# Three split float32r products in place of full float32 products, in a local attention and in a last tanh layer

## What was changed

In `local_attention` the product with `G` is done for two tiles at a time, 256 columns, and both it and the value product take split operands: each operand is a float32r high part and a float32r rest, and three products (high by high, high by low, low by high) replace one full float32 product. The value product gets a 274th column, of zeros. ScalarE copies the pair's transpose out twice, 128x512 each, and GpSimd forms the rest. The ring of transposes has three pairs in place of four tiles, scores and all that follows them come one step later, and on GpSimd the mask row of a tile (`add_row`) stands before the pair's difference (`low_xT`). In the last tanh stage the product is split in the same way; there VectorE forms the rest, reading PSUM. The `t6` stage is as it was.

```diff
@@ tanh_ffn
+        split = out is not None
+        PARTS = ((0, 0), (0, 1), (1, 0)) if split else ((0, 0),)
-                    for c in range(HC):
-                        last = nc.tensor.matmul(psY[i % len(psY)][:, 0:HID], xT[:, i % RING, c, :], wc[:, c, :], start=(c == 0), stop=(c == HC - 1))
+                    steps = [(a, b, c) for a, b in PARTS for c in range(HC)]
+                    for n, (a, b, c) in enumerate(steps):
+                        last = nc.tensor.matmul(psY[i % len(psY)][:, 0:HID], xT[:, i % RING, a, c, :], wc[:, b, c, :],
+                                                start=(n == 0), stop=(n == len(steps) - 1))
...
+                if split:
+                    act.wait_ge(wc_loaded, 16)
+                    nc.scalar.copy(wc[:, 0], wc_raw[:]).then_inc(wc_high, 1)
...
+                def low_xT(i):
+                    dve.wait_ge(xT_high, i + 1)
+                    high, low = (xT[:, i % RING, part].rearrange("p c t -> p (c t)") for part in range(2))
+                    nc.vector.tensor_tensor(low, psT[i % len(psT)][:, 0:HID], high.bitcast(F32), ALU.subtract).then_inc(xT_ready, 1)
...
+                if split:
+                    dve.wait_ge(wc_high, 1)
+                    nc.vector.tensor_tensor(wc[:, 1], wc_raw[:], wc[:, 0].bitcast(F32), ALU.subtract).then_inc(wc_ready, 1)
+                    for i in range(AHEAD):
+                        low_xT(i)
                 for i in range(NT + 4):
                     if i < NT:
                         add_bias(i)
+                    if split and i + AHEAD < NT:
+                        low_xT(i + AHEAD)
@@ local_attention, TensorE
+                def project_z(p):
+                    pe.wait_ge(xT_low, p + 1)
+                    if p == 0:
+                        pe.wait_ge(w_split, 1)
+                    if p >= 1:
+                        pe.wait_ge(z_ready, p)
+                    for e in range(HC):
+                        for n, (a, b, c) in enumerate((a, b, c) for a, b in PARTS for c in range(HC)):
+                            last = nc.tensor.matmul(ps_z[:, e * 2 * P:(e + 1) * 2 * P], G[:, a, c, e * P:(e + 1) * P], xnT_parts[:, p % RING, b, c],
+                                                    start=(n == 0), stop=(n == HC * len(PARTS) - 1))
+                    last.then_inc(z_done, 1)
...
+                    for n, (a, b, c) in enumerate((a, b, c) for a, b in PARTS for c in range(HC)):
+                        last = nc.tensor.matmul(ps_v[:, 0:EVEN], xnT_parts[:, i // 2 % RING, a, c, own_half(i)], wv_parts[:, b, c],
+                                                start=(n == 0), stop=(n == HC * len(PARTS) - 1))
...
-                for i in range(NT + 5):
-                    if 5 <= i:
-                        weigh(i - 5)
-                    if 4 <= i < NT + 4:
-                        turn_p(i - 4)
+                for i in range(NT + 6):
+                    if 6 <= i:
+                        weigh(i - 6)
+                    if 5 <= i < NT + 5:
+                        turn_p(i - 5)
+                    if 3 <= i < NT + 3:
+                        scores(i - 3)
+                    if i % 2 == 0 and i < NT:
+                        turn_x(i // 2)
+                    if i % 2 == 0 and 2 <= i < NT + 2:
+                        project_z(i // 2 - 1)
                     if 2 <= i < NT + 2:
-                        scores(i - 2)
-                    if i < NT:
-                        turn_x(i)
-                    if 1 <= i < NT + 1:
-                        project(i - 1)
+                        project_v(i - 2)
@@ ScalarE
+                    nc.scalar.copy(xnT_parts[:, p % RING, 0].rearrange("p c t -> p (c t)"), ps_xT[:])
+                    nc.scalar.copy(xnT[:, p % RING].rearrange("p c t -> p (c t)"), ps_xT[:]).then_inc(xT_ready, 1)
@@ VectorE, once
+                nc.vector.tensor_tensor(G[:, 1].rearrange("p c d -> p (c d)"), ps_z[:], G[:, 0].rearrange("p c d -> p (c d)").bitcast(F32), ALU.subtract
+                                        ).then_inc(w_split, 1)
                 dve.wait_ge(w_ready, 8)
+                c.then(nc.vector.tensor_copy(wv_parts[:, 0], wv[:]))
+                nc.vector.tensor_tensor(wv_parts[:, 1], wv[:], wv_parts[:, 0].bitcast(F32), ALU.subtract).then_inc(w_split, 1)
@@ GpSimd
+                def low_xT(p):
+                    pool.wait_ge(xT_ready, p + 1)
+                    nc.gpsimd.tensor_tensor(xnT_parts[:, p % RING, 1], xnT[:, p % RING], xnT_parts[:, p % RING, 0].bitcast(F32), ALU.subtract
+                                            ).then_inc(xT_low, 1)
...
-                for i in range(NT + 2):
-                    if i < NT:
-                        normalize(i)
-                    if 2 <= i:
-                        add_row(i - 2)
+                normalize(0)
+                normalize(1)
+                for i in range(NT + 3):
+                    if 3 <= i:
+                        add_row(i - 3)
+                    if i % 2 == 0 and i < NT:
+                        low_xT(i // 2)
+                    if i + 2 < NT:
+                        normalize(i + 2)
```

More of the change, by code:

```diff
@@ L163, in ps @@
             return ctx.enter_context(nc.psum_tensor(f"{tag}_{name}", shape, dt))
-        wc = sb("wc", [P, HC, HID])
+        split = out is not None
+        PARTS = ((0, 0), (0, 1), (1, 0)) if split else ((0, 0),)
+        KIND = F32R if split else F32
+        wc = sb("wc", [P, 2 if split else 1, HC, HID], KIND)
+        wc_raw = sb("wc_raw", [P, HC, HID]) if split else wc[:, 0]
         bias_all = sb("bias_all", [P, HID])
-        xT = sb("xT", [P, RING, HC, P])
+        xT = sb("xT", [P, RING, 2 if split else 1, HC, P], KIND)
         pre = sb("pre", [P, 4, HID])
@@ L177, in tanh_ffn @@
         pre_ready, th_ready, x_ready = sem("pre_ready"), sem("th_ready"), sem("x_ready")
+        wc_high, wc_ready, xT_high = sem("wc_high"), sem("wc_ready"), sem("xT_high")
         with nc.Block() as block:
@@ L181, in _ @@
             def _(sp):
-                sp.dma_start(wc[:], R.centred_dram).then_inc(wc_loaded, 16)
+                sp.dma_start(wc_raw[:] if split else wc_raw, R.centred_dram).then_inc(wc_loaded, 16)
                 sp.dma_start(bias_all[:], bias.rearrange("(a d) -> a d", a=1).broadcast_to([P, HID])).then_inc(bias_loaded, 16)
@@ L208, in _ @@
                     turn(i)
-                pe.wait_ge(wc_loaded, 16)
+                if split:
+                    pe.wait_ge(wc_ready, 1)
+                else:
+                    pe.wait_ge(wc_loaded, 16)
                 for i in range(NT):
@@ L220, in copy_xT @@
                         act.wait_ge(psY_ready, i - RING + 1)
-                    nc.scalar.copy(xT[:, i % RING].rearrange("p c t -> p (c t)"), psT[i % len(psT)][:, 0:HID]).then_inc(xT_ready, 1)
+                    nc.scalar.copy(xT[:, i % RING, 0].rearrange("p c t -> p (c t)"), psT[i % len(psT)][:, 0:HID]
+                                   ).then_inc(xT_high if split else xT_ready, 1)
                 def tanh(i):
@@ L2448, in local_attention @@
     WIDE = RAW + E
+    EVEN = WIDE + 1
+    PARTS = ((0, 0), (0, 1), (1, 0))
+    RING = 3
     GROUPS = ((0, TB), (TB, 4 * TB), (4 * TB, NT))
@@ L2461, in local_attention @@
         w = sb("w", [P, 3, HC, HID])
-        G = sb("G", [P, HC, HID])
-        wv = sb("wv", [P, HC, WIDE])
+        G = sb("G", [P, 2, HC, HID], F32R)
+        wv, wv_parts = sb("wv", [P, HC, EVEN]), sb("wv_parts", [P, 2, HC, EVEN], F32R)
         bqk, bz = sb("bqk", [P, 6]), sb("bz", [P, HC])
@@ L2467, in local_attention @@
         xn = sb("xn", [P, 4, HID])
-        xnT = sb("xnT", [P, 4, HC, P])
-        zT = sb("zT", [P, 2, HC, P])
+        xnT, xnT_parts = sb("xnT", [P, RING, HC, 2 * P]), sb("xnT_parts", [P, RING, 2, HC, 2 * P], F32R)
+        zT = sb("zT", [P, 2, HC, 2 * P])
         v = sb("v", [P, 4, WIDE])
@@ L2491, in local_attention, with own_half @@
         ones_ready, cleared, wg_ready = sem("ones_ready"), sem("cleared"), sem("wg_ready")
+        w_split, xT_low = sem("w_split"), sem("xT_low")
         before_ready, centre_ready, L_ready, x_out = sem("before_ready"), sem("centre_ready"), sem("L_ready"), R.x_out
+        def own_half(j):
+            return slice(j % 2 * P, (j % 2 + 1) * P)
         source = A["L0_attn_a_x"]
@@ L2552, in _, with turn_x @@
                 last.then_inc(w_done, 1)
[L2554 to L2557, removed]
+                def turn_x(p):
+                    pe.wait_ge(xn_ready, 2 * p + 2)
+                    if p >= 1:
+                        pe.wait_ge(xT_ready, p)
                     for c in range(HC):
-                        last = nc.tensor.transpose(ps_xT[:, c * P:(c + 1) * P], xn[:, i % 4, c * P:(c + 1) * P], R.ident[:])
+                        for j in range(2):
+                            last = nc.tensor.transpose(ps_xT[:, (2 * c + j) * P:(2 * c + j + 1) * P], xn[:, (2 * p + j) % 4, c * P:(c + 1) * P], R.ident[:])
@@ L2560, in turn_x @@
```

(76 more changed lines are left out.)

## What the kernel has to compute

```python
def _L0_attn_a_ref(x, Wq, bq, Wk, bk, Wv, bv):        # layer 1, HEADS = 16
    xh = x.reshape(batch, HEADS, len_ // HEADS, hidden)
    q = jnp.einsum('bhcd,ed->bhce', xh, Wq) + bq
    k = jnp.einsum('bhcd,ed->bhce', xh, Wk) + bk
    v = jnp.einsum('bhcd,ed->bhce', xh, Wv) + bv
    score = jax.nn.softmax(jnp.einsum('bhce,bhke->bhck', q, k), axis=-1)
    out = jnp.einsum('bhck,bhke->bhce', score, v)
    return out.reshape(batch, len_, hidden)
...
def _L1_ffn_ref(x, weight, aux_weight1, aux_weight2, bias):   # layers 6 and 8
    h = jnp.einsum('btc,cd->btd', x, weight)
    h = jnp.einsum('btc,cd->btd', h, aux_weight1)
    h = jnp.einsum('btc,cd->btd', h, aux_weight2)
    return jnp.tanh(h + bias)
...
x = x + _L0_attn_a_ref(_layernorm(x), ...)
...
x = x + _L1_ffn_ref(_layernorm(x), ...)
```

## Baseline

| stretch of the span, us | PE busy, us | DVE | ACT | POOL | granted clock |
|---|---|---|---|---|---|
| whole, 3761.8 | 3470.2 | 2374.5 | 2133.1 | 1519.0 | 0.968 |
| 20 to 30 (first stage, weights being folded) | 6.14 | 1.87 | 2.74 | 1.63 | 0.50 |
| 100 to 120 (first stage, with the statistics of later tiles) | 18.75 | 17.33 | 6.26 | 8.99 | 1.00 |
| 160 to 180 (first stage, after them) | 20.00 | 13.86 | 7.25 | 9.97 | 1.00 |
| 3720 to 3740 (last stage) | 20.00 | 9.07 | 13.07 | 13.51 | 1.00 |

### One profiled run, no edit

One profiled execution on the slowest core, in us unless ns is written; L12 is line 12 of the kernel. 1 busy time (PEld: TensorE's weight loads), 2 busy tenths in 40 slices (PEclk: granted clock), 3 DMA queues, 4 the chain that ended last, 5 costly groups with the idle time before them and its releaser, 6 DMA issues. The chain is left out here.

```text
span 3761.8 us, 116155 instructions
## 1 busy us (share of the span) xinstructions
PE 3470.2 (92%) x44726; PEld 3097.6 (82%) x44726; DVE 2374.5 (63%) x6500; ACT 2133.1 (57%) x6558; POOL 1519.0 (40%) x2293
## 2 busy tenths in 40 slices
PE   8948999699839999899999999999988999999998
PEld 7838999677629999798899999999976777777777
DVE  6774555688765555455544444444446899999994
ACT  3345555555446555344444444444444888888895
POOL 3444665210035655344444444544445222222215
PEclk9979999899969999899999999999998999999999
DMA  4143443411253444200000000000000000000002
GB/s 123 35 148 99 93 93 69 135 52 47 63 188 81 93 94 84 85 3 3 3 3 3 3 3 3 3 3 3 3 6 16 2 2 2 2 2 2 2 2 94
DMA packets 137869, 164.61 MB, mean 44 GB/s; under 512 B 11376, under 2 KB 127232, under 8 KB 137344
## 3 DMA queue, kind: packets, MB, share of 16 engines
q1 hardware_dynamic: 112768, 123.79, 10.3%
q0 software_dynamic: 24576, 33.57, 5.4%
HBM read 97.16 MB, written 60.16 MB: 42 GB/s over the span
## 5 line engine op out<-in xcount | busy, mean ns | idle before, releaser
L2313 ACT ACTIVATE wa_S<-wa_S,wa_top 128x256 f32<-128x256 f32 x1024 | 512.0, 507 | 105.3 <-DVE wa_top L2381 104.4
L1897 DVE TENSOR_TENSOR so_raw<-so_rows,so_masks 128x1024 f32<-128x1024 f32 x256 | 313.5, 1225 | 227.5 <-PE so_rows L1597 219.7
L2381 DVE CUSTOM_DVE_ANT_0 wa_S<-wa_bank,wa_band 128x256 f32<-128x256 f32 x1024 | 366.8, 419 | 10.2 <-issue 9.6
L1976 POOL TENSOR_TENSOR so_more<-so_compact,so_head 128x384 f32<-128x384 f32 x224 | 185.4, 828 | 338.2 <-PE so_bankC L1679 307.8
L2230 PE MATMUL wa_bank<-ident,wa_S 128*128 128x128 f32 x2048 | 283.8, 276 | 30.5 <-ACT wa_probT L2320 29.7
L2230 PEld LDWEIGHTS wa_bank<-ident,wa_S 128*128 128x128 f32 x2048 | 228.9, 141 | 73.4 <-ACT wa_S L2313 37.2
L1886 DVE SCALAR_TENSOR_TENSOR so_compact<-so_compact,so_bankX 128x96 f32<-128x96 f32 x192 | 48.8, 254 | 354.7 <-PE so_bankX L1715 354.7
L1813 ACT COPY so_O<-so_bankC 128x128 f32<-128x128 f32 x256 | 68.4, 267 | 307.8 <-PE so_bankC L1679 307.8
L1981 POOL TENSOR_TENSOR so_OT<-so_O,so_OT 128x128 fp32r<-128x128 f32 x256 | 117.5, 459 | 307.5 <-ACT so_OT L1819 307.4
L611 POOL DMA_INDIRECT sum_dram<-y,rows x128 | 223.3, 1745 | 29.4 <-issue 26.7
L689 ACT ACTIVATE m4e_hT<-m_bank,m4e_bias 128x256 fp32r<-128x256 f32 x256 | 126.9, 496 | 148.2 <-PE m_bank L641 141.3
(11 more groups left out here) (438 smaller groups left out, 10062.9 us busy)
## 6 DMA issues: line engine op xcount, KB each, us to landing
m_w_raw<-in_L_ffn_W_dram SPq DMA_DIRECT2D x64, 512.0 KB, 3.7
sum_dram<-X SPq DMA_DIRECT2D x16, 1024.0 KB, 4.5
X<-sum_dram SPq DMA_DIRECT2D x16, 1024.0 KB, 7.8
X<-in_L_attn_a_x_dram SPq DMA_DIRECT2D x8, 1024.0 KB, 12.0
xn_dram<-m2r_xn SPq DMA_DIRECT2D x16, 512.0 KB, 4.5
sp_gx<-gate_dram SPq DMA_DIRECT2D x64, 128.0 KB, 2.8
xn_dram<-m4r_xn SPq DMA_DIRECT2D x16, 512.0 KB, 4.4
out_dram<-X SPq DMA_DIRECT2D x8, 1024.0 KB, 4.4
```

Source lines behind the costliest of these rows:

```text
L1897: nc.vector.tensor_tensor(AB[:, t % 2].rearrange("p h m t -> p h (m t)"), rows4[:, :, 0:2 * P], masks[:].rearrange("p m t -> p (m t)")[:, ...
L1976: nc.gpsimd.tensor_tensor(state[:, t % UT], compact[:, t % UT, :, None, :].broadcast_to([P, 3, HG, DK]), head[:, None, :, None].broadcast_ ...
L2313: nc.scalar.activation(S[:, n % 2, z], S[:, n % 2, z], ACT.Exp, bias=top[:, n % 2, z:z + 1], scale=-1.0, accum_out=sums[:, i % 2, SET * c ...
L2381: nc.vector.tensor_tensor_reduce(out=S[:, n % 2, z], in0=bS[g][:, eo * SPAN:(eo + 1) * SPAN], in1=band[:], scale=-(D ** -0.5), scalar=3e38 ...
```

## Expected

TensorE's instruction spacing was taken to set the time in both stages. The first stage's 18 us less about 3 and 1.5 (net 13.5) and the last stage's 7.5 make 21 us less: 3746 us, between 3731 and 3763.

## On the chip

Change in run time: -0.26%.

The changed kernel takes 3758.12 us (median of 13 runs, 3754.28 to 3764.08); 13 runs of the kernel before, beside them, have a median of 3767.97 us. The ratio is 0.9974 with a 95% interval of 0.9967 to 0.9982: about 10 us less, where 21 us were forecast.

What follows compares the result with a forecast made beforehand.

Steps and rivals of the forecast that it cites:

- TensorE's spacing sets the time in both stages, VectorE only comes close during the statistics: Steady part of both stages: TensorE has no gap between tiles, 3.04 and 1.08 us per tile; VectorE 17.33 us busy of 20.
- 0.30 us saved per tile over 60 tiles, 18 us: First stage: split products save 0.37 us per tile at most, counted as 0.30 for unequal steps and waits; 18 us.
- 4.5 us for splitting weights and one more step of pipeline: First stage's added start: about 3 us for splitting G and value weights, 1.5 us for one more pipeline step.
- the last stage falls from 1.08 to 0.93 us per tile, 9 us, less 1.5 us for its start: Last stage: six split instructions replace four, 0.15 us saved times 62, less 1.5 us for splitting weights: 7.5 us.
- the loop of a pair through GpSimd as the way to end slower: First stage: if GpSimd's loop takes 6.5 us per pair, not 5.4, some 15 us are lost: 3775 us; slower had chance 0.08.

## Review

### Why the prediction was right in direction and twice too large

**The main cause.** The kernel gained 10 us and not 21 because the first stage gained 2.6 us where 13.5 were forecast. Alone, the local attention's change ran at a ratio of 0.9993 (0.9984 to 1.0003); the last tanh stage's change alone ran at 0.9983 (0.9974 to 0.9993), which is 6.4 us and nearly all that was measured. TensorE's saving in the first stage was real, but for the first 25 of 64 tiles it could not be had, because the pace there was set by a loop through VectorE and TensorE: z of a pair is done, VectorE copies it, copies v, makes statistics of later tiles, does the residual, and only then may TensorE weigh into the only PSUM tile of its kind and go on to the next z. (The later tiles' statistics are made only up to about tile 25.) That loop took 5.91 to 6.25 us per pair against the 6.08 us of two tiles before (two times 3.04). With the same work on VectorE and the statistics of every second step moved ahead of the copy of z, where VectorE waited for TensorE, the pairs took 5.60 us and the kernel 3750.86 us, ratio 0.9956 (0.9942 to 0.9971).

Where the missing 11 us of the first stage are, the traces show tile by tile. From tile 4 to tile 24, where the loop runs, the copies of v took 60.3 us where they took 60.7: 5.6 us short of the 6 us forecast for 20 tiles. Over the first four tiles they took 15.6 us where they took 13.6: 3.2 us short, in part because TensorE's granted clock fell to 0.50 there (50 to 52 us). With the statistics moved the clock stayed at 1.00 there and these tiles took 13.1 us. Behind tile 24 the gain is 1.7 us short of 0.30 us per tile, and the first tile is 0.4 us later than forecast.

**Step: TensorE's spacing sets the time in both stages, VectorE only comes close during the statistics.** Right for the last stage and, nearly, for the first behind tile 24. Wrong ahead of it. The forecast looked at VectorE's busy time (17.33 us of 20 before) and asked whether the work fits. It fits: with the other order VectorE was busy 18.50 us of 20 and TensorE had no gap. What counted was where in VectorE's queue the statistics stand, between the copy of z and the residual for which TensorE waits.

**Step: 0.30 us saved per tile over 60 tiles, 18 us.** This is the term that failed: it counted one saving for all tiles alike. From tile 24 to tile 63 the copies of v took 109.7 us where they took 119.7: 0.26 us per tile, or 0.24 in the regular pairs (3.04 - 2.80). From tile 0 to tile 24 they took 75.9 us where they took 74.3: a loss of 1.6 us instead of a gain of 7.2. The forecast of 0.30 us did allow for waits on the residual in the short steps, but only as 0.07 us per tile, everywhere alike. TensorE's own work was judged well: with a second PSUM tile for the weighed values most late pairs took 5.39 us, 0.34 us less per tile than before, where 0.37 was given as the most.

**Step: 4.5 us for splitting weights and one more step of pipeline.** About right in size, wrong in its parts, so its size is partly luck. The first copy of v came 4.9 us later behind the folded weights' products. Of those, 1.9 us went with the order on GpSimd: tiles 2 and 3 were normalised behind the first difference, and their transposes stood before the first product with G on TensorE. With four tiles normalised first, in one run, that product began 7.7 us behind the weights' products and not 9.5, and the delay of the first copy fell from 4.9 to 2.6 us; the other 0.5 us lie in the speed of the first value product. The splitting of the weights cost nothing there: VectorE had finished it at 30.7 us, and the first product with G began at 35.65 us.

**Step: the last stage falls from 1.08 to 0.93 us per tile, 9 us, less 1.5 us for its start.** Right in its mechanism and near in size: 0.93 us per tile in the trace. From the stage's first transpose to the end of the span it is 73.2 us (3762.1 - 3688.9) where it was 80.9 (3761.8 - 3680.9), 7.7 us less, and 6.4 us by the runs. The start was sized too small: the first product begins 5.6 us behind the first transpose where it was 3.3, 2.2 us more and not 1.5, and from there on the stage gains 10 us.

**Step: the loop of a pair through GpSimd as the way to end slower.** It didn't bind. In the stretch with the statistics GpSimd waited up to 1.45 us for ScalarE before each difference, and pairs fell to 5.60 us there with the statistics moved and, late in the stage, to 5.39 us with a second PSUM tile, GpSimd's work unchanged in both. A loop did eat the gain, but another one.

### What to carry to other kernels

When two engines with in-order queues wait for each other once per step, walk the loop: from one product through everything that stands before the next release on the other engine, back to the same product. Here that sum, and not the larger busy share, was the pace, and work that nobody waits for cost nearly its full time inside it (taking 0.74 us of statistics out of the loop shortened it by 0.64 us here). Doing two tiles at once makes one copy twice as wide (0.69 us where it was 0.42) and puts it all ahead of the next residual, so look then for what can move into the wait that the long step creates.

A single PSUM tile ties the producer to the slowest part of the consumer's order; a second one took the last 0.2 us per pair away here, and in the busier stretch it took 0.3 us per pair and handed the rest of the wait on to the next single tile, that of the scores.

### What the runs showed that was not expected

Products of the weights that no kernel here changes ran at two speeds, right at the start of the span. Sixteen of them with one column each, in the changed kernel:

```profile
18.29 3.57 PE L2569 MATMUL la_ps_S<-la_bqk,la_w 128*128 128x1 f32 x16
```

and in the kernel with four tiles normalised ahead, where TensorE's instructions up to there are the same:

```profile
17.31 1.95 PE L2569 MATMUL la_ps_S<-la_bqk,la_w 128*128 128x1 f32 x16
```

The products of the weights end 12.7 us after the first of them began in three of the seven traces (the changed kernel, the one with two PSUM tiles, the one with the old last stage) and 9.6 to 9.8 us after it in the other four, two of which have the changed first stage. So some 3 us of the 8.2 us by which the first copy of v came later in the changed kernel don't come with the change in every execution. Seven traces can't tell whether it makes them more frequent: it was three of five with the changed first stage and none of two without. What selects the speed is open.

The granted clock doesn't name the slow products. From 20 to 30 us it reads 1.00 in all three traces with the slow ones and 0.50 to 0.55 in the four with the quick ones, where it falls between 18 and 22 us, about when the sixteen one-column products end or later. And in the changed kernel the first twelve products with G, at 35.65 us, took 2.91 us where they later take 1.67, beside a reading of 1.00:

```profile
36.00:38.00 2.00, 2.00 (x11) 2.00 (x11) 0.00 (x0) 1.95 (x3) 0.81 (x1) 1.00 0.00 0
```

With four tiles normalised ahead the same twelve took 2.92 us beside a reading of 0.50 (30 to 32 us). So in the first 40 us of the span the time of an instruction tells TensorE's speed, and that column alone does not.

The stages between, whose instructions are the same, drift by several us from one execution to another: the last stage's first transpose began at 3680.9 us before and at 3688.9 us after, although the first stage ended at about the same time. A change of 10 us can't be read from two spans.
